# A three-step weight sum, decay constants with their sign, an earlier low router product, and new queue orders

## The edit

Every queue gets a new order. Besides, `sum_weights` on VectorE has three operations instead of five, with one step of it now on GpSimd in `norm_weights`; the decays read constants that carry the minus sign, so that two operations on VectorE are gone; in tile 8 the low part of the router's product is issued after the first pass of the experts instead of after the second; the second exponent table, the square root table and `roots_b` get a wait each; `gate` waits for the combinations of the tile before; and the numbers of matmuls on ones are changed. The diff, cut to the parts that follow:

```diff
+                pool.wait_ge(s_norm2, 2)
+                pool.tensor_scalar(wsq[:], wsq[:], EPS32, 1.0 / D, ALU.add, ALU.mult).then_inc(s_norm2, 1)
...
+            norm_weights()
             pad_values()
-            norm_weights()
             decayed_k(0)
+            own_heads(0)
+            causal_decay()
             decayed_k(1)
-            own_heads(0)
             decayed_k(2)
             own_heads(1)
-            causal_decay()
+            expert_differences(0)
+            own_heads(2)
             decayed_k(3)
...
             def token_decays():
                 act.wait_ge(ld_c, 16)
-                act.wait_ge(s_neg, 2)
-                act.activation(lam_k[:], neg_s[:], ACT.Exp, scale=c[:, C_REV:C_REV + 1])
+                act.wait_ge(ld_sm, 16)
+                act.activation(lam_k[:], sm[:, S_S:S_S + HEADS], ACT.Exp, scale=c[:, C_REV:C_REV + 1])
                 for k in range(KH):
-                    act.activation(lam_q[:, k, :], c[:, C_TT:C_TT + P], ACT.Exp, scale=neg_sf[:, k:k + 1])
-                act.activation(lam_p[:], neg_sf[:], ACT.Exp, scale=float(P)).then_inc(s_exp, 1)
+                    act.activation(lam_q[:, k, :], c[:, C_TT:C_TT + P], ACT.Exp, scale=sm[:, S_DECAY + k:S_DECAY + k + 1])
+                act.activation(lam_p[:], sm[:, S_DECAY:S_DECAY + KH], ACT.Exp, scale=-float(P)).then_inc(s_exp, 1)
 
             def root_table():
...
             exp_table()
             scaled_weights(1)
             scaled_weights(2)
-            hi_h(0)
             ternary(1)
             ternary(2)
             token_decays()
-            hi_h(1)
+            hi_h(0)
             decays(0)
             evac_qkv(0)
+            hi_h(1)
+            decays(1)
             hi_h(2)
+            evac_qT(0)
             evac_qkv(1)
-            decays(1)
+            evac_kT(0)
+            folded_hi(0)
             evac_qkv(2)
             hi_h(3)
-            evac_qT(0)
-            evac_kT(0)
-            evac_kT(1)
             evac_qT(1)
             evac_qT(2)
...
                 for i, (h, w) in enumerate(((x_hi, we_hi), (x_hi, we_lo), (x_lo, we_hi))):
-                    if i == 2 and g == 0:
+                    if i == (1 if u == LAST else 2) and g == 0:
...
                 if u + 1 < NT:
                     pe.wait_ge(f_lgs, u + 2)
+                elif u + 1 == NT:
+                    pe.wait_ge(f_x, u)
...
             warm_up(4)
             warm_up(6)
+            warm_up(8)
+            sum_magnitudes(0)
+            warm_up(11)
+            turn_h(0)
             warm_up(6)
-            warm_up(3)
-            sum_magnitudes(0)
-            warm_up(10)
-            turn_h(0)
-            warm_up(4)
             project(0)
             turn_h(1)
-            warm_up(4)
+            turn_h(2)
+            turn_qk(0)
+            state_products(0)
+            sum_magnitudes(1)
             project(1)
-            turn_h(2)
-            sum_magnitudes(1)
-            state_products(0)
+            fold(0)
             project(2)
-            turn_h(3)
-            turn_qk(0)
             turn_qk(1)
             state_products(1)
+            turn_h(3)
             turn_qk(2)
             state_products(2)
-            fold(0)
             project(3)
             scores(0)
+            fold(1)
+            state_products(3)
+            turn_h(4)
             turn_qk(3)
-            state_products(3)
-            fold(1)
+            heads(0)
             scores(1)
-            turn_h(4)
-            heads(0)
             project(4)
...
             state_b(3)
             values_b(4)
-            experts(7, 0)
             router(7)
             turn_b(5)
+            experts(7, 0)
+            project_k(5)
             experts(7, 1)
-            project_k(5)
+            values_b(5)
             turn_a(6)
             experts(7, 2)
-            values_b(5)
-            mix_out(6)
             own_queries()
             experts(7, 3)
+            mix_out(6)
+            state_b(4)
             own_turns()
             turn_a(7)
+            mix_out(7)
             turn_b(6)
-            state_b(4)
-            mix_out(7)
+            scores(8)
             project_k(6)
-            scores(8)
             values_b(6)
             turn_b(7)
             project_k(7)
...
             def sum_weights():
 
                 dve.wait_ge(s_mean, 2)
-                dve.wait_ge(s_norm2, 2)
-                dve.tensor_tensor(usc[:, 0:1], wscale[:, 1:2], wscale[:, 1:2], ALU.mult)
-                dve.tensor_scalar(wsq[:], wsq[:], EPS32, 1.0 / D, ALU.add, ALU.mult).then_inc(s_sumw0, 1)
+                dve.wait_ge(s_norm2, 3)
+                dve.tensor_tensor(usc[:, 0:1], wscale[:, 0:1], wscale[:, 1:2], ALU.mult).then_inc(s_sumw0, 1)
+                dve.tensor_scalar(wsq[:], wsq[:], wscale[:, 1:2], wscale[:, 1:2], ALU.mult, ALU.mult).then_inc(s_sumw, 1)
                 dve.wait_ge(s_sumw0, 1)
-                dve.tensor_scalar(usc[:, 1:2], usc[:, 0:1], EPS32 * NORM_EPS / QK_SCALE ** 2, None, ALU.mult).then_inc(s_sumw1, 1)
-                dve.wait_ge(s_sumw1, 1)
-                dve.tensor_scalar(usc[:, 1:2], usc[:, 1:2], wscale[:, 0:1], wscale[:, 0:1], ALU.mult, ALU.mult)
-                dve.tensor_scalar(wsq[:], wsq[:], usc[:, 0:1], None, ALU.mult).then_inc(s_sumw, 1)
+                dve.tensor_scalar(usc[:, 1:2], usc[:, 0:1], usc[:, 0:1], EPS32 * NORM_EPS / QK_SCALE ** 2, ALU.mult,
+                                  ALU.mult).then_inc(s_sumw1, 1)
...
             def gate(u):
                 since(dve, f_oh, 2 * u + 2)
+                since(dve, f_acc, E * u)
                 dve.tensor_tensor(gates[:], oh[:, 0, :], oh[:, 1, :], ALU.add).then_inc(f_gate, 1)
...
             scaled_weights(0)
             clipped_weights(0)
             clipped_weights(1)
+            clipped_weights(2)
+            ternary(0)
             centred(0)
-            ternary(0)
-            clipped_weights(2)
-            lo_h(0)
-            negative_decays()
+            value_scales(0, 1, 0)
             statistics(1)
             statistics(2)
+            lo_h(0)
             mean_h(1)
+            mean_h(2)
             centred(1)
-            mean_h(2)
             centred(2)
-            value_scales(0, 1, 0)
-            lo_h(1)
             statistics(3)
             statistics(4)
+            statistics(5)
+            magnitudes(2)
             mean_h(3)
...
             combine(7, 0)
             combine(7, 1)
             combine(7, 2)
             combine(7, 3)
+            combine(7, 4)
+            lo_a(6)
+            factors(6, 0)
+            features(6, 0)
+            combine(7, 5)
+            combine(7, 6)
             residual_f(6)
+            combine(7, 7)
             stats_b(6)
             mean_b(6)
             spread_b(6)
-            factors(6, 0)
-            features(6, 0)
-            combine(7, 4)
-            combine(7, 5)
-            combine(7, 6)
-            combine(7, 7)
+            lo_a(7)
             norm_b(6)
-            lo_a(7)
-            lo_b(6)
             residual_f(7)
             stats_b(7)
+            lo_b(6)
             mean_b(7)
             spread_b(7)
-            features(7, 256)
+            mask(8, 0)
             norm_b(7)
             factors(7, 256)
-            mask(8, 0)
+            features(7, 256)
             lo_b(7)
             mask(8, 1)
+            factors(8, 256)
             features(8, 256)
-            factors(8, 256)
             pick_state()
             head_sums()
             head_norms()
...
             lo_x(8)
             logits(8)
             best(8)
...
-    a[:, C_DIFF:C_DIFF + P] = np.maximum(t - p, 0)
+    a[:, C_DIFF:C_DIFF + P] = -np.maximum(t - p, 0)
     a[:, C_BLOCK:C_BLOCK + P] = p // DH == t // DH
-    a[:, C_TT:C_TT + P] = t
+    a[:, C_TT:C_TT + P] = -t
     a[:, C_IOTA:C_IOTA + E] = np.arange(E)
     a[:, C_EVEN:C_EVEN + 1] = p // DH % 2 == 0
     a[:, C_ODD:C_ODD + 1] = p // DH % 2 == 1
-    a[:, C_REV:C_REV + 1] = P - p
+    a[:, C_REV:C_REV + 1] = p - P
     a[:, C_VALID:C_VALID + NT] = np.arange(NT) >= OWN - core
```

More of the change, by code:

```diff
@@ L571, in decays @@
                     h = head_of(m // 4, m % 4)
-                    last = act.activation(decay[:, m, :], c[:, C_DIFF:C_DIFF + P], ACT.Exp, scale=neg_s[:, h:h + 1])
+                    last = act.activation(decay[:, m, :], c[:, C_DIFF:C_DIFF + P], ACT.Exp, scale=sm[:, S_S + h:S_S + h + 1])
                 last.then_inc(s_exp, 1)
@@ L771, in _ @@
             expert_hi(0, 3)
+            hi_z(2)
+            squares_o(2)
+            hi_h(6)
             gelu(0, 0)
@@ L1270, in _ @@
             project(5)
+            project_out(1)
+            sums(1)
             turn_qk(5)
             turn_x(0)
-            project_out(1)
             state_products(5)
-            sums(1)
             experts(0, 0)
-            router(0)
-            experts(0, 1)
             inter(2)
@@ L1281, in _ @@
             turn_h(6)
+            experts(0, 1)
```

(326 more changed lines are left out.)

231 lines of the change are left out of this document (101 added, 130 removed).

## The program it belongs to

```python
x = x_in                                             # (1024, 256), float32
# a: decayed attention with ternary weights, 16 heads of 16, chunks of 128
h = rmsnorm(layernorm(x), qkv_norm_w)
q, k, v = h @ weight_quant(qkv_w).T                  # weights scaled by mean(|w|), rounded to -1, 0, 1
mask[t, s] = exp(-s_h * (t - s)) for t >= s          # per head, per chunk
o = scale * (((q k^T) * mask) v + (q * exp(-s_h t)) S)
S = exp(-s_h * 128) * S + (k * exp(-s_h (128 - t)))^T v
x = x + rmsnorm(rmsnorm(o, norm_w, 1e-6), proj_norm_w) @ weight_quant(proj_w).T
# f: 8 experts, 2 chosen for each token
gates = top-2 of softmax(layernorm(x) @ router_w + router_b), renormalized
x = x + (sum_e gates_e * gelu(layernorm(x) @ expert_w[e] + expert_b[e])) @ out_w + out_b
# b: linear attention with products of two projections as q and k, chunks of 64, norm per head
x = x + attn_b(layernorm(x))
x = x + f(layernorm(x))                              # the same experts again
```

## The kernel as it stood

| | |
|---|---|
| median of 3 runs | 191.47 us (190.75 to 192.03) |
| the profiled execution | 193.32 us, span of its slowest core 191.5 us |
| spans of the 8 cores | 186.9 to 191.5 us |
| mean granted clock of the 8 cores | 0.978 to 1.000 |
| PE busy | 173.9 us (91%) |
| VectorE (DVE) busy | 153.6 us (80%) |
| ScalarE (ACT) busy | 83.9 us (44%) |
| GpSimd (POOL) busy | 61.2 us (32%) |

### Profiler output for the unedited kernel

The page is one execution under the profiler, slowest core; times in us unless marked ns, Lnnn a source line. Parts: engine busy times, 40 slices in busy tenths (PEclk is TensorE's granted clock), DMA queues, the critical chain, the costliest instruction groups (busy, mean ns, idle before and its releaser), DMA issues. The chain is left out here.

```text
span 191.5 us, 4408 instructions; the slowest of 8 cores (186.9 to 191.5 us)
## 1 busy us (share of the span) xinstructions
PE 173.9 (91%) x1570; PEld 152.0 (79%) x1570; DVE 153.6 (80%) x435; ACT 83.9 (44%) x208; POOL 61.2 (32%) x85
## 2 busy tenths in 40 slices
PE   7959699788799999999999999999899988899793
PEld 7959599676587978979979988988788867777682
DVE  0847989898989998998998989989888896814482
ACT  2237959566665426436044224234234326120440
POOL 5000537869863441122610425114123131110200
PEclk9978879999999999999999999999999999999998
DMA  6999997000000000000000000000000000000000
GB/s 177 135 257 246 318 295 240 7 0 3 0 0 5 0 2 3 3 0 0 0 5 2 3 0 0 3 0 2 3 0 0 3 0 2 3 0 0 0 3 27
DMA packets 4117, 8.38 MB, mean 44 GB/s; under 512 B 512, under 2 KB 1920, under 8 KB 3840
## 3 DMA queue, kind: packets, MB, share of 16 engines
q1 hardware_dynamic: 4096, 8.10, 15.6%
HBM read 7.96 MB, written 0.13 MB: 42 GB/s over the span
## 5 line engine op out<-in xcount | busy, mean ns | idle before, releaser
L1638 DVE SCALAR_TENSOR_TENSOR wout_f<-hb,gates,wout_f 128x256 f32<-128x256 f32 x63 | 32.4, 514 | 3.3
L669 ACT ACTIVATE hb<-EX 128x512 f32<-128x512 f32 x35 | 20.4, 601 | 25.3 <-PE EX L1120 23.2
L1120 PE MATMUL EX<-we_hi,x_hi 128*128 128x512 f32 x70 | 23.6, 418 | 0.3 <-issue 0.3
L1120 PE MATMUL EX<-we_hi,x_lo 128*128 128x512 f32 x70 | 22.1, 397 | 0.0
L1120 PE MATMUL EX<-we_lo,x_hi 128*128 128x512 f32 x70 | 22.0, 395 | 0.0
L402 POOL TENSOR_TENSOR rs_f<-var_f,mhalf 128x1 f32<-128x1 f32 x9 | 5.6, 622 | 32.5 <-DVE var_f L1575 32.5
L1120 PEld LDWEIGHTS EX<-we_lo,x_hi 128*128 128x128 f32 x70 | 13.2, 188 | 3.2
L1120 PEld LDWEIGHTS EX<-we_hi,x_lo 128*128 128x128 f32 x70 | 13.0, 188 | 3.1 <-DVE x_lo L1587 0.2
L1120 PEld LDWEIGHTS EX<-we_hi,x_hi 128*128 128x128 f32 x70 | 11.5, 189 | 1.9 <-issue 0.7
L886 PE MATMUL S<-ones 128*128 128x128 f32 x74 | 12.1, 334 | 1.0 <-POOL mhalf L356 1.0
L886 PEld LDWEIGHTS S<-ones 128*128 128x128 f32 x74 | 11.6, 247 | 1.0 <-POOL mhalf L356 1.0
(11 more groups left out here) (251 smaller groups left out, 499.7 us busy)
## 6 DMA issues: line engine op xcount, KB each, us to landing
we_f<-in_wexp SPq DMA_DIRECT2D x2, 1024.0 KB, 13.3
wqkv_f<-in_wqkv SPq DMA_DIRECT2D x2, 384.0 KB, 4.1
rw<-in_rows SPq DMA_DIRECT2D x1, 644.0 KB, 15.8
xs<-in_x SPq DMA_DIRECT2D x1, 640.0 KB, 12.3
sbd<-in_wlast SPq DMA_DIRECT2D x2, 256.0 KB, 7.1
kT<-in_wlast SPq DMA_DIRECT2D x2, 256.0 KB, 8.2
c<-in_cst SPq DMA_DIRECT2D x1, 266.5 KB, 9.2
xs<-in_x SPq DMA_DIRECT2D x1, 256.0 KB, 9.5
```

The source lines that it names most:

```text
L669: act.activation(hb[:, g, :], EX[:, g % 2, :], ACT.Gelu_apprx_tanh).then_inc(f_gelu, 1)
L1120: last = pe.matmul(EX[:, g % 2, :], h[:, P * k:P * k + P], w[:, k, group(g)], start=(k == 0 and i == 0), stop=(k == KH - 1 and i == 2))
L1638: dve.scalar_tensor_tensor(out=acc[:, e % 2, :], in0=h, scalar=gates[:, e:e + 1], in1=acc[:, (e + 1) % 2, :], op0=ALU.mult, op1=ALU.add).t ...
```

## Measured

Run time went up by 0.57%.

The changed kernel takes 192.66 us (median of 20 runs, 191.53 to 193.39), the kernel before 191.57 us (median of 20 runs): ratio 1.0057, 95% interval 1.0034 to 1.008. That is 1.1 us slower, where 2.6 us faster was forecast. Executions in which a die ran slow, at a lower clock, are left out of every ratio and table here. In a later repetition on another chip the same two kernels gave 192.55 and 191.70 us, ratio 1.0057 (1.0023 to 1.009).

What follows compares the result with a forecast made beforehand. The prediction took the kernel as bound by TensorE in its middle, so only the ends could give time: 1.5 + 0.7 + 0.4 = 2.6 us, from 191.5 to 188.9 us, with a range of 187.0 to 191.5.

Steps and rivals of the forecast that it cites:

- The front term: Front, VectorE and TensorE taking turns: shorter weight sums and earlier decays gain 1.5 of some 4 us at the slowest core.
- The other half of the front term: Front, ScalarE: eight decays, 2.45 us, move ahead of the first projection and fill a wait; part of the 1.5 us.
- The strongest way to the other side: Near 18 us: second projection behind first state products, TensorE idles 2 us more, clock falls on more cores, making 192.5 us.
- The late term: Late: statistics of tile 6 (0.76 us) move behind tile 7's last combination, for which TensorE idled 0.80 us; 0.7 us gained.
- The router term: Last tile: low router product skips waiting for the low expert weights' pass, combinations run without a gap; 0.4 us gained.

## Looking back

### Why the prediction was wrong

The forecast was 188.9 us (187.0 to 191.5) with faster the likeliest; the measured time is 192.66 us against 191.57, ratio 1.0057: slower, and outside the range.

**The main cause: one call moved on GpSimd, which was overlooked.** It had no term in the sum. The change puts GpSimd's clearing of the value buffer (1.8 us) behind the squares of the norm weights. Before, it ran at 1.3 us, with VectorE idle; now it starts at 9.4 us, on top of VectorE's first scaling of the weights, on which all of the start hangs. That scaling takes 2.19 us instead of 0.48. TensorE waits 2.2 us for the first normalized tile, and on four of eight cores its clock falls near 13 us. Moved back in the changed kernel, this call turns the ratio from 1.0057 to 0.9978; put late in the kernel before, it alone gives 192.37 us against 191.22, ratio 1.0071. The Trainium skill, page SBUF — State Buffer, section "Who interferes with whom", has the rule: VectorE in a mode that uses both of its ports and GpSimd lock each other out of the shared pair for a whole instruction. By it the trace agrees: the scaling ends 0.27 us after the clearing. Which of the two came first the rows do not settle: the scaling is shown from 9.27 us, the clearing from 9.38, and a short GpSimd operation ahead of it from 9.25.

**The front term, 1.5 us gained from shorter weight sums and earlier decays, failed, and for the same reason.** It rested on an operation of 1.85 us on two columns in the weight sums, taken for a cost of that operation. It was the same lock: GpSimd masked the decays at that moment, for 2.39 us. With the three-step sums, the signed constants and the earlier router product alone, in the old order, the new operation on those columns takes 2.43 us beside the masking, and the kernel 191.56 us against 191.99 (ratio 0.9991, no difference within its interval), with nothing gained from the first projection to the first scores. In the changed kernel another scaling stands opposite the masking, and takes 2.02 us. That an operation of two elements lasted twelve times as long as its like should have sent the eye to the neighbour engine at the same time.

**The other half of the front term was right in kind, and was spent ahead of itself.** The decays did fill a wait. On a core of full clock of either profiled execution, the first projection starts 3.2 us later than before (14.9 for 11.7 us), the first scores only 1.0 us later (28.9 for 27.9): the new order won back 2.2 us in between. Some 1.7 of the 3.2 us are the clearing. Most of the rest is the new order: two weight operations (0.7 us) now stand ahead of the first normalized tile on VectorE, and ScalarE's three kinds of token decays ahead of its first copy (0.5 us). The sum was also read off one core, the slowest, whose start was 2.7 us later than that of a core of full clock, behind a load (14.4 for 11.7 us); its low clock in the front was in part that core's own.

**The strongest way to the other side that was named had the right mechanism in the wrong place.** It was that TensorE idles near 18 us, behind the first state products, and that its clock falls, for 192.5 us. That this is near the measured 192.66 is luck. There TensorE idled in the kernel before (busy for 2.3 of 4 us on seven cores, with a low stretch behind it on five of eight, counting the core that started late); now it is busy for 3.63 of 4 us, and no core has a low stretch behind that. The gap came later: from 32 to 36 us it is busy for 1.70 of 4 us on the slowest core, since the low part of the folded weights stands behind two maskings, the state and a weight operation on VectorE. That weight operation takes 1.17 instead of 0.41 us, beside GpSimd's last difference of expert weights, as the change moved both: some 0.75 of the 1.4 us that TensorE waits are of the same kind as the main cause, though no run moved them apart. Behind the gap the granted clock is at its lower level, 1.2 GHz, from 35.5 us on, and so it is on seven of eight cores. This is a second cost of its own, and as large as the first. With the two waits filled by matmuls on ones that end about when the waits do, the kernel takes 191.30 us against 191.99 before, ratio 0.9975; with filling and clearing both mended it takes 189.26 against 191.70, ratio 0.9895 (0.9833 to 0.9957), the sum of the two gains within that interval. On one chip 25% of the changed kernel's cores have a mean clock of 0.995 and above, and 50% of those of the kernel before; at full clock their spans are alike, 187.7 and 187.8 us. The Trainium skill, page TensorE: Matmul & The Clock Gate, section "What's actually happening", says that a gate gives the array one of two clocks by how busy it has lately been; the trace agrees, as the fall followed the gap on seven of eight cores and was absent from all where fillers stood in it.

**The late term, 0.7 us from moving the statistics of tile 6, was not gained.** The wait of TensorE before the turn of tile 7 fell from 0.80 to 0.34 us, but behind the turn it now waits 0.47 us for ScalarE's copy, as the work that stood between them was moved away. From that turn to the last turn for attention b it is 5.9 us on all eight cores, for 5.4 before on all but one: 0.5 us lost on the way, where 0.7 were to be won.

**The router term, 0.4 us from issuing the low product one pass sooner in the last tile, brought 0.1 us, and 0.2 us in the old order.** From the start of the last router to the last turn it is 7.9 us, for 8.0 before, and 7.8 with the three-step sums, the signed constants and the earlier router product alone in the old order. The combinations do not run without a gap, as was assumed: they catch up with the gelus and wait for them (0.30 us once).

So of the changed kernel's parts, the clearing costs 1.0 to 1.3 us on a core of full clock, and all the rest gives back about as much; the low clock, on more cores than before, is then what the slowest core shows. Up to 0.7 us of the rest may be the three-step sums, the signed constants and the earlier router product, which alone brought cores of 0.995 and above from 187.7 to 187.0 us; where in the middle it is gained was not isolated.

### What to carry to other kernels

Go through a reordering by pairs of engines that can hold each other up, as VectorE and GpSimd did here: for every GpSimd instruction of a microsecond or more, look at what VectorE does at its new time, and put clearings that wait for nothing where VectorE is idle. An instruction whose time is far out of line with its like may be held up by something: look at the other engine's timeline before you count it as a cost that goes away with the instruction. Read the rows of more than one core before you size a term: a late load on the slowest core can look like a cost of the kernel. Where TensorE has to wait twice in a few microseconds, look at the granted clock behind the gap, and size fillers from the trace (matmuls seen, not matmuls written), since a filler that outlasts the wait costs what the clock gives back.

### What was not expected of the hardware

- An instruction of two elements on each partition (128x2) was held for 1.86 us by the rest of GpSimd's masking in the kernel before (core 7, until 27.16 us; the masking ends at 27.14), while two of one element just ahead of it, under the same masking, took 0.15 and 0.27 us. The Trainium skill, page VectorE: DVE Perf Modes, section "Side-by-side: where the cycles go for N=2048 bf16", ties the modes that need both ports to single-source operations in SBUF whose outermost dimension above one is even, or equal for source and destination. Two elements meet that, and the trace agrees; a single element has no such dimension, and those two instructions were not held. One of 128x2 took only 0.16 us, but it began 0.02 us ahead of the masking.
- The clock fell behind a gap that was far from total: TensorE was busy for 1.70 of 4 us and waited 1.1 and 1.4 us. Another core of the same execution was busy for only 1.38 of these 4 us, waited 1.5 and 1.4 us, and kept full clock, and in the repetition four of eight cores kept it (two of them busy for 1.80 and 1.51 of 4 us). So the gap makes a fall likely and not certain.
